# First layer of an adapted residual stack: four rows of tiles side by side, contraction outermost

### Which function is being tuned?

```
x = x + x @ W.T + b + 2 * (x @ A0[id]) @ B0[id]          # first layer: W 1024 x 1024, rank 16
g = x @ Wg.T + 0.5 * lora;  u = x @ Wu.T + 0.5 * lora     # 1024 -> 2752
x = x + (silu(g) * u) @ Wd.T + 0.5 * lora                 # 2752 -> 1024
x = x + (x @ B2[id].T) @ A2[id].T                         # rank 16
x = x + (x @ B3[id]) @ A3[id]                             # rank 16
```

### What does the change do?

Rows 0 to 3 of the first layer are worked side by side in the four `acc` banks with the contraction tile as the outer loop. Their weights, and x, come in five parts of 1, 1, 2, 2 and 2 contraction tiles of all four rows; the first two parts of x are issued by ScalarE. The projection `t0` follows them, then rows 4 to 7 in banks of their own, with their split parts in the (still unused) memory of `act_both`. The adapter's terms of rows 0 to 3 are added after row 4. Units 4 and 5 are loaded with no wait for the split of x; the orders of units, rows, clears and gathers on ScalarE, VectorE and GpSimd change with it.

```diff
-X_PARTS = [(0, 1), (1, 3), (3, 5), (5, 8)]
-W_PARTS = [(0, 0, 2), (0, 2, 4), (0, 4, 6), (0, 6, 8), (1, 0, 4), (1, 4, 8), (2, 0, 8), (3, 0, 8)]
+SIDE = 4
+PARTS = [(0, 1), (1, 2), (2, 4), (4, 6), (6, 8)]
...
-FIRST_ADD = 2
+A_B_ZEROED = 2
+FIRST_ADD = SIDE
...
+UNITS_BEHIND = {1: (7,), 3: (8,), 4: (9,), 7: (10, 11)}
...
+        l0_bank = acc + [proj[1], proj[2], proj[3], acc[3]]
...
+        spare = act_both.rearrange("p f s n -> p (f s n)")
+        def split_home(u):
+            if SIDE <= u < KH:
+                at = (u - SIDE) * 2 * UNIT
+                return spare[:, at:at + UNIT], spare[:, at + UNIT:at + 2 * UNIT]
+            r = ring_index(u) % RING
+            return whi[:, r, :], wlo[:, r, :]
...
         def _(sp):
+            for n, (a, b) in enumerate(PARTS):
+                for q in range(SIDE // 2):
+                    src = weights[q].rearrange("p (t u) -> p t u", t=2)[:, :, a * P:b * P]
+                    at = (a * SIDE + 2 * q * (b - a)) * P
+                    dst = raw.rearrange("p s u -> p (s u)")[:, at:at + 2 * (b - a) * P]
+                    sp.dma_start(dst.rearrange("p (t c) -> p t c", t=2), src).then_inc(first_in[n][q], 16)
+                if n >= 2:
+                    sp.dma_start(res[:, a:b, :], x[:, a:b, :]).then_inc(x_in[n], 16)
+            for u in range(SIDE, SIDE + 2):
+                sp.dma_start(raw_unit(u), weights[u // 2][:, u % 2 * UNIT:(u % 2 + 1) * UNIT]).then_inc(alone_in[u % 2], 16)
...
         def _(act):
...
-            for n in range(len(W_PARTS)):
-                first_hi(n)
-                if n == 0:
-                    first_x_hi(0)
-                if n + 1 < len(X_PARTS):
-                    first_x_hi(n + 1)
-                if W_PARTS[n][0] == 2:
-                    a0_hi()
+            for n, (a, b) in enumerate(PARTS):
+                act.wait_ge(x_in[n], 16)
+                rounded(xhi[:, a:b, :], res[:, a:b, :]).then_inc(x_hi, 1)
+                first_hi(n)
+            a0_hi()
+            unit_hi(SIDE)
             b0_hi()
+            unit_hi(SIDE + 1)
             round_rows(t0, T_0)
+            unit_hi(SIDE + 2)
             for m in range(KH):
-                if m < KH - 1:
-                    unit_hi(m + RING)
+                x1_round(m)
+                for u in UNITS_BEHIND.get(m, ()):
+                    unit_hi(u)
                 if m == 3:
                     agu_hi()
-                x1_round(m)
-            unit_hi(KH - 1 + RING)
...
         def _(dve):
...
+            a0_lo()
+            unit_lo(SIDE)
             dve.wait_ge(bias_mask_in, 16)
-            dve.wait_ge(zeroed, N_ZEROED)
             b0_lo()
+            unit_lo(SIDE + 1)
             sum_rows(t0, T_0)
             dve.wait_ge(t_rounded, T_0)
             rows_of(r0, rows_sum).then_inc(rows_ready, 1)
+            unit_lo(SIDE + 2)
             for m in range(KH):
                 x1(m)
-                if m < KH - 1:
-                    unit_lo(m + RING)
+                x1_low(m)
+                for u in UNITS_BEHIND.get(m, ()):
+                    unit_lo(u)
                 if m == 3:
                     agu_lo()
-                x1_low(m)
-            unit_lo(KH - 1 + RING)
...
         def _(pe):
...
-            for m in range(KH):
-                if m >= 4:
-                    pe.wait_ge(x1_done, m - 3)
-                if m >= RING:
-                    unit_ready(m)
+            hi_flat, lo_flat = (t.rearrange("p r u -> p (r u)") for t in (whi, wlo))
+            for k in range(KH):
+                pe.wait_ge(x_split, part_of(k) + 1)
+                pe.wait_ge(split_done, part_of(k) + 1)
+                a, b = PARTS[part_of(k)]
+                for m in range(SIDE):
+                    at = (a * SIDE + m * (b - a) + k - a) * P
+                    c = slice(at, at + P)
+                    mm(acc[m][:], hi_flat[:, c], x_both[:, k].rearrange("p s n -> p (s n)"), k == 0)
+                    ins = mm(acc[m][:, 0:TB], lo_flat[:, c], xhi[:, k, :])
+                if k % 2:
+                    ins.then_inc(unit_used, 1)
+            pe.wait_ge(factor_done, F_A0)
+            pe.wait_ge(zeroed, A_B_ZEROED)
+            for k in range(KH):
+                ins = project(t0, a_first[:, k, :], x_both[:, k], k == 0, k == KH - 1)
+            ins.then_inc(t_full, 1)
+            for m in range(SIDE, KH):
+                unit_ready(m)
+                if m == KH - 1:
+                    pe.wait_ge(x1_done, SIDE)
                 for k in range(KH):
...
-                if m == 1:
-                    pe.wait_ge(factor_done, F_A0)
-                    pe.wait_ge(zeroed, N_ZEROED)
-                    for k in range(KH):
-                        ins = project(t0, a_first[:, k, :], x_both[:, k], k == 0, k == KH - 1)
-                    ins.then_inc(t_full, 1)
                 if m == FIRST_ADD:
                     pe.wait_ge(factor_done, F_B0)
                     pe.wait_ge(rows_ready, T_0)
                     for late in range(FIRST_ADD):
                         add_b0(late)
-                if m >= FIRST_ADD:
-                    add_b0(m)
+                add_b0(m)
...
             pe.wait_ge(factor_done, F_AGU)
+            pe.wait_ge(x1_done, SIDE + 1)
```

More of the change, by code:

```diff
@@ L56, with part_of @@
 OUT_ORDER = [0, 4, 1, 5, 2, 3, 6, 7]
-assert W_PARTS[-1][0] + 1 <= RING
+assert SIDE == RING
 T_0, T_GU, T_D, T_UV = range(1, 5)
 def split_count(u):
[L65 to L72, removed]
+    return len(PARTS) + u - SIDE + 1
+def part_of(k):
+    return [k < b for _, b in PARTS].index(True)
 def ring_index(u):
@@ L181, in adapted_layers @@
         bias_mask_in = sem("bias_mask_in")
-        x_in = [sem(f"x_in{k}") for k in range(len(X_PARTS))]
-        first_in = [sem(f"first_in{n}") for n in range(len(W_PARTS) + 2)]
+        x_in = [sem(f"x_in{n}") for n in range(len(PARTS))]
+        first_in = [[sem(f"first_in{n}_{q}") for q in range(SIDE // 2)] for n in range(len(PARTS))]
+        alone_in = [sem(f"alone_in{n}") for n in range(2)]
         raw_in = [sem(f"raw_in{s}") for s in range(RAWS)]
@@ L259, in raw_unit, with first_cols @@
             return raw[:, (u // 2) % RAWS, (u % 2) * UNIT:(u % 2 + 1) * UNIT]
+        def first_cols(t, dims, n):
+            a, b = PARTS[n]
+            return t.rearrange(dims)[:, a * SIDE * P:b * SIDE * P]
+        spare = act_both.rearrange("p f s n -> p (f s n)")
[5 more added lines that the diff above has]
+            return whi[:, r, :], wlo[:, r, :]
@@ L262, in _ @@
         @block.sync
         def _(sp):
[L264 to L271, removed]
-                if n == 0:
-                    load_x(0)
-                if n + 1 < len(X_PARTS):
-                    load_x(n + 1)
@@ L280, in _ @@
+            for u in range(SIDE, SIDE + 2):
+                sp.dma_start(raw_unit(u), weights[u // 2][:, u % 2 * UNIT:(u % 2 + 1) * UNIT]).then_inc(alone_in[u % 2], 16)
             for q in range(EARLY, N_LOADS):
                 s = q % RAWS
-                if q >= RAWS:
+                if q < RAWS + SIDE // 2:
+                    sp.wait_ge(split_done, part_of(KH // 2 * (q - RAWS + 1) - 1) + 1)
+                else:
                     sp.wait_ge(split_done, split_count(2 * (q - RAWS) + 1))
@@ L318, in _ @@
                                allow_small_or_imprecise_dtypes=True).then_inc(warm_made, 1)
-            pool.dma_start(ids_rule_sb[:], ids_rule).then_inc(ids_in, 16)
             pool.dma_start(bias_mask_sb[:], bias_mask).then_inc(bias_mask_in, 16)
@@ L324, in _ @@
                 nc.gpsimd.memset(bgu_rule[:, 1, n:n + 1], n).then_inc(bgu_ruled, 1)
-            for t in (a_first[:, :, GRP:P], b_first[:], r_gate[:], r_up[:], bgu_f[:, FULL * P:NF * P], fold_rows[:],
-                      fold_low[:], ad_f[:, :, 0:GRP]):
+            for t in (a_first[:, :, GRP:P], b_first[:]):
                 nc.gpsimd.memset(t.bitcast(F32), 0.0).then_inc(zeroed, 1)
-            pool.wait_ge(zeroed, 3)
-            nc.gpsimd.affine_select(unit_matrix[:], r_gate[:, 0:P].bitcast(F32), [[-1, P]], ALU.not_equal,
-                                    1.0, base=0, channel_multiplier=1).then_inc(unit_made, 1)
             pool.wait_ge(rows_known, 1)
@@ L333, in _ @@
             gather(G_B0, b_raw[0:GRP], b0)
+            for t in (r_gate[:], r_up[:], bgu_f[:, FULL * P:NF * P], fold_rows[:], fold_low[:], ad_f[:, :, 0:GRP]):
+                nc.gpsimd.memset(t.bitcast(F32), 0.0).then_inc(zeroed, 1)
+            pool.wait_ge(zeroed, A_B_ZEROED + 1)
+            nc.gpsimd.affine_select(unit_matrix[:], r_gate[:, 0:P].bitcast(F32), [[-1, P]], ALU.not_equal,
+                                    1.0, base=0, channel_multiplier=1).then_inc(unit_made, 1)
+            pool.wait_ge(split_done, len(PARTS) - 1)
             gather(G_AGU, agu_raw[:], agu)
-            pool.wait_ge(split_done, split_count(4))
+            pool.wait_ge(split_done, split_count(6))
             pool.wait_ge(rows_known, 2)
@@ L367, in b0_hi @@
             def b0_hi():
```

(103 more changed lines are left out.)

### What did one profiled run look like?

How to read it: one execution, slowest core, us unless ns; L and a number is a source line. 1 busy time by engine, 2 the same in 40 slices (tenths; PEclk the granted TensorE clock), 3 DMA queues, 4 the chain that set the end, 5 groups by cost and what they waited for, 6 DMA issues and landing times.

```text
span 245.4 us, 3500 instructions; the slowest of 8 cores (240.8 to 245.4 us)
## 1 busy us (share of the span) xinstructions
PE 232.3 (95%) x1358; PEld 204.8 (83%) x1358; DVE 160.3 (65%) x251; ACT 130.1 (53%) x216; POOL 19.3 (8%) x35
## 2 busy tenths in 40 slices
PE   7389799999999999999999999999999999999990
PEld 7178689888888888888888888888988888888990
DVE  1535899679866687657888666866856565565221
ACT  3453565368755567545777547755744443333011
POOL 8500110004310100000200000000000000000000
PEclk9758999999999999999999999999999999999996
DMA  6998588637997576654598554555584657600005
GB/s 132 197 282 290 206 221 245 191 119 205 297 285 273 175 227 183 178 175 135 172 261 266 186 178 123 182 174 176 191 211 159 191 164 208 203 9 0 0 3 171
DMA packets 8912, 44.43 MB, mean 181 GB/s; under 512 B 1120, under 2 KB 2288, under 8 KB 4672
## 3 DMA queue, kind: packets, MB, share of 16 engines
q1 hardware_dynamic: 7632, 40.11, 55.1%
q0 software_dynamic: 1120, 3.84, 6.3%
q10 hardware_dynamic: 144, 0.26, 0.3%
HBM read 43.16 MB, written 1.05 MB: 180 GB/s over the span
## 4 chain that ended last, share of the span: by engine, by line
PE 87%; DMA 6%; SPq 3%; DVE 1%; ACT 1%; issue 0%
PE acc L798 82%; DMA raw<-in_weights 6%; PE proj L798 4%; SPq L270 2%; SPq L266 1%; DVE b_first L570 1%; ACT whi L357 0%; DVE wlo L561 0%; ACT rows_hi L357 0%; ACT res L551 0%; DVE r L653 0%; DVE r_uv L653 0%; DVE rows_sum L649 0%
## 5 line engine op out<-in xcount | busy, mean ns | idle before, releaser
L798 PE MATMUL acc<-x_both,whi 128*128 128x512 f32 (+1 forms) x424 | 148.3, 392 | 4.7 <-DVE x_both L561 4.1
L798 PE MATMUL acc<-x_both,wlo 128*128 128x256 f32 x408 | 115.8, 284 | 0.0
L561 DVE TENSOR_TENSOR wlo<-raw,whi 128x1024 fp32r<-128x1024 f32 (+2 forms) x76 | 88.6, 1167 | 33.2 <-ACT whi L357 33.2
L798 PEld LDWEIGHTS acc<-x_both,whi 128*128 128x128 f32 x424 | 80.0, 191 | 21.0 <-issue 5.2
L357 ACT ACTIVATE whi<-raw 128x1024 fp32r<-128x1024 f32 (+2 forms) x76 | 76.5, 1007 | 21.7 <-PE acc L798 13.4
L798 PEld LDWEIGHTS acc<-x_both,wlo 128*128 128x128 f32 x408 | 78.7, 193 | 1.3
L798 PE MATMUL acc<-act_both,whi 128*128 128x512 f32 (+1 forms) x189 | 59.6, 370 | 0.0
L798 PE MATMUL acc<-act_both,wlo 128*128 128x256 f32 x168 | 47.0, 280 | 0.0
L798 PEld LDWEIGHTS acc<-act_both,whi 128*128 128x128 f32 x189 | 34.1, 188 | 5.8
L798 PEld LDWEIGHTS acc<-act_both,wlo 128*128 128x128 f32 x168 | 31.7, 189 | 0.1
L357 ACT ACTIVATE x_both<-res 128x256 fp32r<-128x256 f32 (+2 forms) x20 | 9.2, 461 | 35.6 <-DVE res L676 16.7
(11 more groups left out here) (116 smaller groups left out, 140.0 us busy)
## 6 DMA issues: line engine op xcount, KB each, us to landing
raw<-in_weights SPq DMA_DIRECT2D x33, 1024.0 KB, 6.0
raw<-in_weights SPq DMA_DIRECT2D x4, 512.0 KB, 11.4
raw<-in_weights SPq DMA_DIRECT2D x4, 128.0 KB, 4.6
res<-in_x SPq DMA_DIRECT2D x2, 256.0 KB, 4.7
raw<-in_weights SPq DMA_DIRECT2D x2, 256.0 KB, 9.2
raw<-in_last_weights SPq DMA_DIRECT2D x1, 512.0 KB, 3.7
out_y<-res SPq DMA_DIRECT2D x4, 128.0 KB, 2.4
res<-in_x SPq DMA_DIRECT2D x1, 384.0 KB, 6.8
```

Of the source, the lines that this page charges most:

```text
L561: return nc.vector.tensor_tensor(dst, src, hi.bitcast(F32), ALU.subtract)
L798: return pe.matmul(dst, stationary, moving, start=start, stop=stop)
```

### How long did it take before?

| what | value |
|---|---|
| time, median of 3 runs | 246.67 us (245.24 to 246.78) |
| profiled execution, span of its slowest core | 245.4 us (cores 240.8 to 245.4) |
| TensorE busy (PE) | 232.3 us, 95% |
| VectorE busy (DVE) | 160.3 us, 65% |
| ScalarE busy (ACT) | 130.1 us, 53% |
| split of a unit: DVE `wlo`, ACT `whi`, mean | 1167 ns, 1007 ns |
| mean granted TensorE clock, die 0 / die 1 | 0.974 / 0.981 |
| TensorE waits in the first 60 us, longest first | 4.1 us for `x_both` (DVE), 1.4 us for the warm-up data, 1.3 us for `r0`, 0.6 us for `wlo` |
| chain that ended last | PE 87%, DMA 6%, the DMA queue of SyncE 3%, DVE 1%, ACT 1% |

### What was expected?

The first layer's end was taken as bound by loads, then VectorE. A first sum 1.2 us later and a following stretch near 22 us as before gave about +1 us: 247.5 us, range 242.5 to 251.5.

### What happened to the run time?

The kernel now needs 4.6% more time.

The changed kernel takes 257.18 us (median of 4 runs, 256.01 to 259.07) against 246.34 us: a ratio of 1.0455, 95% interval 1.0415 to 1.0495. It is slower by about 11 us.

What follows compares the result with a forecast made beforehand.

Steps and rivals of the forecast that it cites:

- the first sum's delay: First layer: VectorE's first sum of a finished row starts near 27.9 us, 1.2 us later than before.
- last part at 18 us: Loads of rows 0-3 and x: the last part lands at 18 us, at 215 to 287 GB/s and a slower start.
- 9.9 us from landing to first sum: Behind the last part: split at 20.3 us, multiplied by 23.1 us, projection and row 4 4.7 us, first sum 27.9 us.
- 8 x 0.35 us: TensorE on the last part of rows 0-3: eight steps at full clock, 0.35 us each, done by 23.1 us.
- This stretch stays near 22 us: From the first sum to behind the first gate-up block, with VectorE as good as unbroken: length stays near 22 us.
- 2.4 us saved and about 4 us added: VectorE behind the first sum: units 4 and 5 already split saves 2.4 us; unhidden rounding adds about 0.5 us for eight rows.
- the reading that VectorE sets this end: First layer before the change: loads, then VectorE set the end, VectorE as good as unbroken from 26.72 to 48.69 us.
- The other side: Early work keeps TensorE's clock up, last part near 15 us, first sum 2 to 3 us earlier, 243.5 us; over 1% faster: 0.26.
- about +1 us: Whole kernel: later first sum plus a stretch staying near 22 us sum to about +1 us, so 247.5 us.

### Why was the prediction wrong?

The main cause: rows worked side by side end together behind the last part of the loads, and only then, and behind the adapter's projection and row 4, can VectorE begin its sums of the eight rows. The change moved the first of these sums from 25.3 to 34.1 us (means over the cores), while everything behind it took as long as before up to about 1 us (21.0 to 22.5 us to the end of the first gate-up block, then 193.6 to 194.9 us; before, 21.5 to 21.6 and 193.7 us). The matmuls that TensorE does earlier shorten nothing on that path. When the adapter's terms were made late in the kernel before, with VectorE's changed order but without a changed load, the first sum came at 30.5 us and the kernel took 253.5 us. When the late first sum was taken out of the changed kernel (by leaving out the adapter's term of rows 0 to 3), together with the small pieces of the loads and VectorE's order, the first sum came at 24.8 us and the kernel took 247.1 us, a ratio of 1.0006 (0.9977 to 1.0035) to the kernel before.

Point by point:

- The step that failed is the size of the first sum's delay. The prediction put the first sum at 27.9 us, 1.2 us later than before; it came at 35.06 us on the core profiled, 8.3 us later. Two terms were too small.
- The larger one: "last part at 18 us". It was 23.74 us on that core, 22.2 us in the mean. The estimate took the 215 to 287 GB/s that the old, larger pieces reached; between 10 and 20 us that core got 144 and 231 GB/s, and the mean over the cores was 229 GB/s instead of 265. With the first rows' weights laid out so that each part is one transfer with pieces of 2 or 4 KB, the last part landed 2.8 us earlier in the mean and the kernel took 253.6 us. Competition with the loads of rows 4 and 5 (units 4 and 5), issued without a wait, was only 1.1 us of it: with them held back the kernel took 257.9 us.
- The smaller one: 9.9 us from landing to first sum. It was 11.3 us on that core and 11.9 us in the mean. The split of the last part took 2.9 us instead of 2.3 (x and weights pass ScalarE and VectorE one behind the other), and behind row 4 the split of unit 6, which VectorE's fixed order puts ahead, held the first sum up. On three cores most of the eight steps of the last part ran at the lower clock level, 1.5 us more than the 8 x 0.35 us of the prediction.
- "This stretch stays near 22 us" was nearly right for the changed kernel: from the first sum to VectorE's first operation behind the first gate-up block it took 23.0 us on every core, 22.0 us before. The reason given holds there: two units are split already, but no rounding is hidden any more (0.48 us of waiting in each row). With the units' splits put back between a row's sum and its low part, and ScalarE's roundings with them, the stretch to the block's last `agu_f` projection shrank from 21.0 to 22.5 us to 18.0 to 19.6 us, and the kernel took 254.1 us. The prediction's own terms, 2.4 us saved and about 4 us added, make 23.6 us of its 22, and so +2.8 us in all and not +1; that slip is not what made the miss.
- For the kernel before, the reading that VectorE sets this end was wrong: there TensorE had no gap from the first sum to the end of the block on any core, and its own work filled the 21.5 us. In the changed kernel TensorE has two rows fewer to do in the stretch and stands still for 3.5 to 4.8 us of it, waiting for VectorE and ScalarE. That the length came out alike is luck: two different limits gave it.
- The other side, a last part near 15 us and 243.5 us, asked for an earlier landing than any run of the changed kernel with all the weights gave (the earliest core of all was at 17.5 us). It would not have brought the first sum 2 to 3 us forward either: with the 11.9 us measured from landing to first sum, a landing at 15 us puts the first sum near 27 us (an estimate), later than the 25.3 us of before. With half of the first rows' weights left out the last part landed at 16.1 us in the mean, the first sum came at 28.8 us, and the time was still 1.0176 of the kernel before.
- The sum of "about +1 us" was built on these terms, so 247.5 us was forecast where 257.2 us was measured.

The loss divides by the ratios into three like parts: 1.0455 as changed, 1.0288 with the first rows' weights in the order of the parts, 1.0126 with VectorE's order mended as well, 1.0006 with the first sums released ahead of the projection and row 4. The parts are taken off in this order, and on more than one chip, so their sizes are rough. The last step also leaves out the adapter's term of rows 0 to 3 and moves one row's sum ahead of a unit's split, so it is an upper bound for the wait alone. Whether the contraction-outermost order could gain anything beyond the old time was not tried.

### What carries over to other kernels?

Before work is reordered so that TensorE starts earlier, find the first moment at which the engine that sets the following stretch gets its input, and see which way that moment moves: with several rows side by side all of them end together, behind the last load. In an order fixed by hand, a short operation that waits for another engine belongs behind a long independent one. And parts cut for the order of use should also lie in memory in that order, so that a part stays one transfer with long pieces.

### What did the runs show of the hardware that was not expected?

Pieces of 512 B and 1 KB instead of 2 and 4 KB, with twice as many transfers for the same bytes, made the last part land at 22.2 us instead of 19.4 us (means); from 10 to 20 us the DMA engines were 0.86 to 1.00 busy with 188 to 264 GB/s, instead of 0.98 to 1.03 with 275 to 347 GB/s. The Trainium skill's page "DMA: Bandwidth & Descriptors" gives 512 B in its section "Specifications" as the least transfer for line rate; the smallest pieces here are of that size and not below it. The runs do not tell the pieces from the number of transfers, so they do not decide whether pieces of this size are enough.

A short load on ScalarE's queue was pushed far back beside SyncE's loads. With the first rows' weights laid out so that each part is one transfer, 128 KB of x issued at 1.68 us was waited for until 12.03 us (ScalarE's timeline, slowest core):

```profile
1.68 0.45 ACTq L506 DMA_DIRECT2D res<-in_x  x1
...
12.03 0.42 ACT L368 ACTIVATE x_both<-res 128x256 fp32r<-128x256 f32 x1 [6.94 <-DMA res<-in_x]
...
19.41 0.63 ACT L368 ACTIVATE x_both<-res 128x512 fp32r<-128x512 f32 x1 [0.40 <-DMA res<-in_x]
```

In the changed kernel, where SyncE's loads alone differ, the same load was in use by 7.1 to 9.6 us; with the parts as one transfer it was 10.9 to 12.4 us. The Trainium skill says on the page "DMA: Bandwidth & Descriptors", section "Issuing engines are not separate DMA queues", that transfers of all issuing engines run on the same 16 DMA engines and interleave; this row agrees. So a second issuing engine gave the small load no way of its own.
